# Loading the odd-numbered tiles from ScalarE's DMA queue instead of SyncE's

### Which function is being tuned?

```python
def _gn(v, G=8, eps=1e-5):
    g = v.reshape(B_, G, C_ // G, H_, W_)
    m = jnp.mean(g, axis=(2, 3, 4), keepdims=True)
    s = jnp.var(g, axis=(2, 3, 4), keepdims=True)
    return ((g - m) / jnp.sqrt(s + eps)).reshape(v.shape)
...
Y = None
for i, blocks in enumerate(PARTITIONS):
    Yi = _basis_apply(X, weights[i], blocks, eye_n, ones_n)   # einsum over i, j, c with weights co
    Y = Yi if Y is None else Y + Yi
return Y + jnp.sum(bias)
```

### What does the change do?

SyncE's loop issues the even tiles only. ScalarE issues the odd ones: the first four right after the weights and biases, each later one after the same two waits as before (TensorE and VectorE done with the slot's last tile), in the first two octets behind `keep` of that slot's tile, and the last odd one of each octet behind the copies of `stage_banks`. The small loads that followed tile 7 follow tile 6. Slots, bytes and the order in which the tiles are used are the same.

```diff
--- before.py
+++ after.py
@@ -523,7 +523,7 @@
 
 
             sp.dma_start(const[:, :], const_f32).then_inc(const_in, 16)
-            for t in range(tiles):
+            for t in range(0, tiles, 2):
                 s, out = t % TILE_SLOTS, t - TILE_SLOTS
                 if out >= 0:
                     sp.wait_ge(gram_done, out + 1)
@@ -534,7 +534,7 @@
                         sp.wait_ge(turned, turned_by(out))
                 sp.dma_start(early[:, s * TILE:(s + 1) * TILE],
                              bands[t // tiles_per_band][t % tiles_per_band]).then_inc(v_in[s], 16)
-                if t == TILE_SLOTS - 1:
+                if t == TILE_SLOTS - 2:
                     sp.dma_start(opposite[:, :, :], ins["opposite"]).then_inc(opposite_in, 16)
                     sp.dma_start(dia_in[:, :, :], ins["diagonal"]).then_inc(dia_loaded, 16)
                     sp.dma_start(edge_buf, ins["edge_in"]).then_inc(edge_loaded, 16)
@@ -703,6 +703,18 @@
         def _(act):
             act.dma_start(wt[:, :, :, :].rearrange("p k l o -> p (k l o)"), ins["weights"]).then_inc(weights_in, 16)
             act.dma_start(bias_sb[96:97, :, :].rearrange("p l k -> p (l k)"), ins["biases"]).then_inc(biases_in, 16)
+            def load_odd(t):
+
+                s = t % TILE_SLOTS
+                if t >= TILE_SLOTS:
+                    act.wait_ge(gram_done, t - TILE_SLOTS + 1)
+                    act.wait_ge(summed, t - TILE_SLOTS + 1)
+                act.dma_start(early[:, s * TILE:(s + 1) * TILE],
+                              bands[t // tiles_per_band][t % tiles_per_band]).then_inc(v_in[s], 16)
+
+            for t in range(1, TILE_SLOTS, 2):
+                load_odd(t)
+
             def keep(t):
 
 
@@ -749,7 +761,14 @@
                 if q < turn_octets:
                     for t in range(q * OCTET, (q + 1) * OCTET):
                         keep(t)
+                        if t % 2 and t % OCTET < OCTET - 1:
+                            load_odd(t + TILE_SLOTS)
+                elif q < octets - 1:
+                    for t in range(q * OCTET + 1, (q + 1) * OCTET - 1, 2):
+                        load_odd(t + TILE_SLOTS)
                 stage_banks(q)
+                if q < octets - 1:
+                    load_odd((q + 1) * OCTET - 1 + TILE_SLOTS)
                 if q == turn_octets:
 
                     act.wait_ge(dia_cleared, 1)
```

### What does the profiler show before the change?

How to read it: one execution, slowest core, us unless ns; L and a number is a source line. 1 busy time by engine, 2 the same in 40 slices (tenths; PEclk the granted TensorE clock), 3 DMA queues, 4 the chain that set the end, 5 groups by cost and what they waited for, 6 DMA issues and landing times. The chain is left out here.

```text
span 1012.3 us, 38337 instructions; the slowest of 8 cores (1002.0 to 1012.3 us)
## 1 busy us (share of the span) xinstructions
PE 754.7 (75%) x17197; PEld 639.8 (63%) x17197; DVE 753.1 (74%) x451; ACT 85.5 (8%) x216; POOL 500.1 (49%) x917
## 2 busy tenths in 40 slices
PE   8997766676666776667677777677777779999990
PEld 6897666676666666667666766666666767444440
DVE  2699877887877787878778888787888874477670
ACT  3420000000000000000000000000000011100000
POOL 2188887864655465546554655465546561000000
PEclk9999999999999999999999999999999999799995
DMA  8999999999999999999999999999999999299998
GB/s 273 327 329 332 335 329 327 332 332 336 334 333 334 332 331 335 333 332 334 335 334 330 336 331 335 334 333 333 338 331 329 332 347 325 98 285 323 377 353 326
DMA packets 42755, 329.43 MB, mean 325 GB/s; under 512 B 4866, under 2 KB 5250, under 8 KB 6114
## 3 DMA queue, kind: packets, MB, share of 16 engines
q1 hardware_dynamic: 39024, 295.00, 85.1%
q10 hardware_dynamic: 3698, 34.07, 9.9%
HBM read 295.35 MB, written 33.70 MB: 325 GB/s over the span
## 5 line engine op out<-in xcount | busy, mean ns | idle before, releaser
L1020 PE MATMUL ps<-early 128*64 128x65 f32 x16384 | 577.9, 228 | 224.3 <-PEq L1013 181.0
L837 DVE TENSOR_REDUCE ring_own<-early 128x64 f32<-128x2048 f32 x256 | 582.2, 2287 | 172.9 <-PEq L1014 164.7
L1020 PEld LDWEIGHTS ps<-early 128*64 128x64 f32 x16384 | 543.2, 141 | 259.3 <-issue 258.9
L668 POOL TENSOR_TENSOR col_sum<-col_sum,ring_own 64x64 f32<-64x64 f32 (+7 forms) x544 | 167.4, 308 | 283.3 <-DVE ring_own L837 249.1
L610 POOL TENSOR_TENSOR ring_own<-early,const 32x1024 f32<-32x1024 f32 x64 | 185.6, 2917 | 21.4 <-PEq L1014 10.6
L743 ACT ACTIVATE stage<-ps 128x260 f32<-128x260 f32 x128 | 49.6, 388 | 714.2 <-PE ps L1020 703.0
L846 DVE TENSOR_REDUCE far_sum<-ring_own 32x64 f32<-32x2048 f32 x32 | 72.8, 2276 | 4.0 <-POOL ring_own L610 3.3
L597 POOL TENSOR_TENSOR shared<-shared,stage 128x512 f32<-128x512 f32 x62 | 72.6, 1192 | 0.0
L1217 PE MATMUL ps<-ring_own,mixer 128*128 128x512 f32 x96 | 41.6, 593 | 0.4 <-DVE ring_own L972 0.4
L972 DVE SCALAR_TENSOR_TENSOR ring_own<-ps,row_sum,stage 128x1024 f32<-128x1024 f32 x24 | 29.7, 1279 | 12.7 <-PE ps L1217 12.7
L1217 PE MATMUL ps<-early,mixer 128*128 128x512 f32 x80 | 37.3, 626 | 0.0
(11 more groups left out here) (173 smaller groups left out, 178.8 us busy)
## 6 DMA issues: line engine op xcount, KB each, us to landing
early<-band SPq DMA_DIRECT2D x256, 1032.0 KB, 22.1
strips_out<-ring_own ACTq DMA_DIRECT2D x7, 2048.0 KB, 28.8
ring_own<-strips_in SPq DMA_DIRECT2D x6, 2048.0 KB, 17.7
early<-strips_in SPq DMA_DIRECT2D x5, 2048.0 KB, 26.3
strips_out<-ring_own ACTq DMA_DIRECT2D x8, 1024.0 KB, 20.1
strips_out<-early ACTq DMA_DIRECT2D x4, 2048.0 KB, 31.2
strips_out<-early ACTq DMA_DIRECT2D x4, 512.0 KB, 3.7
const<-const_f SPq DMA_DIRECT2D x1, 838.5 KB, 7.9
```

The source lines that it names most:

```text
L668: last = nc.gpsimd.tensor_tensor(to, to, part_sum[lo:hi, t % sums, h:end], ALU.add)
L837: nc.vector.tensor_reduce(part_sum[:, t % sums].rearrange("p h c -> p c h"), rows_of(s, e), AX.XYZ, ALU.add).then_inc(summed, 1)
L1020: last = mm(regions[lane:lane + WIDE, m // BANK_REGIONS, m % BANK_REGIONS], chunk(i // 2, i % 2, k, False), chunk(i // 2, i % 2, k, True), ...
```

### How long did it take before?

| what | before |
|---|---|
| time, median of 3 runs | 1017.83 us (1016.41 to 1021.19) |
| time of the profiled execution | 1014.19 us |
| its span, slowest core | 1012.3 us |
| spans of the 8 cores | 1002.0 to 1012.3 us |
| TensorE busy | 754.7 us (75%) |
| VectorE busy | 753.1 us (74%) |
| GpSimd busy | 500.1 us (49%) |
| ScalarE busy | 85.5 us (8%) |
| moved by the DMA engines | 329.43 MB, mean 325 GB/s |
| queue q1 (SyncE's loads) | 295.00 MB, 85.1% of 16 engines' span |
| queue q10 (ScalarE's) | 34.07 MB, 9.9% |

### What happened to the run time?

The kernel now needs 0.89% more time.

The changed kernel takes 1025.76 us (median of 12 runs, 1022.70 to 1029.48), the kernel before 1014.43 us on the same chips (12 runs). The ratio is 1.0089, 95% interval 1.0061 to 1.0117: slower by some 9 us. The profiled execution took 1026.95 us, with a span of 1025.1 us on the slowest core, core 6 (1009.7 to 1025.1 us over the cores). Ratios leave disturbed executions out, and each is taken against runs of the kernel before on the same chip, so they are compared here rather than the medians, which lie 11.3 us apart. The intervals are wide, some 2 to 3 us to either side.

What follows compares the result with a forecast made beforehand. The read stage, about 10 to 850 us, was taken as bound by loading. 1017.8 us for the kernel before, minus 10 gained, plus 2 of costs, gave near 1010 us, range 992 to 1024.

Steps and rivals of the forecast that it cites:

- 2 us of costs on the path: Whole kernel: later first tile, ScalarE issue and shared last tiles together were put at 2 us added.
- Half of the idle 0.03 of the DMA share is won, 10 us: Read stage: closing all engine idle time between tiles would give about 20 us; half or less, about 10 us, was counted.
- The first tile lands 4 to 5 us later: Start of read stage: tile 1 runs beside the constants, tile 3 beside tile 0, delaying the first tile 4 to 5 us.
- Loading has eight tiles queued and doesn't run dry: Early read stage: the later first tile costs TensorE work, but loading, with eight tiles queued, continues without running dry.
- The issue on ScalarE, behind its copies, costs nothing: Read stage: issue waits a microsecond or so behind ScalarE's copies, against 22.1 us of loads under way; cost nothing.
- Up to 3 us at the end, as the last odd tiles share with the strip loads: End of read stage: the last odd tiles may share with the strip loads that follow, costing up to 3 us.
- The way to the other side: Read stage: memory sets 333 GB/s, nothing gained, 4.5 and 3 us lost, ending at 1025 us; slower overall had chance 0.19.

### Why was the prediction wrong?

Forecast were 1010 us and a gain. Measured were 1025.76 us, ratio 1.0089 against the kernel before.

The main cause of the outcome is that a read stage bound by its loads got later and no faster. Its last tile sum begins at 837.9 us instead of 830.5 us (medians over the cores). This has two parts, each shown alone to cost something. With only tiles 1, 3, 5 and 7 on the second queue the ratio was 1.0029 (1.0008 to 1.0050): the late start. With only the later odd tiles there it was 1.0042 (1.0013 to 1.0072): the steady stage and its end. Together they would make 1.0071, within the interval of the whole change, 1.0061 to 1.0117; which part is the larger, the intervals don't say. In the profiled executions the last sum was 1.3 and 2.0 us later with one part alone and 7.4 us with both: with one queue the late start was mostly made good by the end of the stage, with two it wasn't. Behind the last sum the median core took 179.7 instead of 175.7 us, beside a lower clock.

In the sum, a gain of 10 us was expected and none came, and 2 us of costs on the path where the whole change, by its ratio, lost 9.

**Half of the idle 0.03 of the DMA share is won, 10 us.** This is the step that failed. It took the engines' idle time between tiles for time in which a second queue moves more bytes. Between 150 and 750 us the share went from 0.972 to 0.976, so a little of the idle time was filled, but a packet of one tile row took 387.0 ns instead of 383.9, 0.8% more, and the rate fell from 333.5 to 332.1 GB/s (medians over the cores). The 341 GB/s of the stretch from 800 to 850 us, on which the gain was sized, belong to a stretch in which strip loads run as well as tile loads, so it was no evidence for what tile loads can reach. That DMAs issued by several engines run on the same 16 DMA engines and interleave, so that only time on the issuing sequencer is saved, is said by the Trainium skill, DMA: Bandwidth & Descriptors, section "Issuing engines are not separate DMA queues". By that rule no gain was to be had, and the trace agrees: 332.1 against 333.5 GB/s.

**The first tile lands 4 to 5 us later.** Right: 16.8 instead of 12.4 us on the slowest cores, 3.6 us in the median of the cores. With the first eight tiles back on one queue it was 12.5 us.

**Loading has eight tiles queued and doesn't run dry.** Wrong, and worth about 3 us: 1.13 MB less had landed by 100 us. Eight tiles last for about 25 us of loading. But TensorE has 4.2 us of work for a tile of the first octet, more than the 3.2 us in which one is loaded, so it starts 4.4 us late and reaches the ninth tile 6.1 us late. Part of the added delay is clock: after the matmuls that it runs on a cleared buffer before any tile is there TensorE idled 4.3 us, not 0.9, and its first 16 transposes took 3.49 instead of 1.94 us. Between 50 and 75 us the slots ran out: the DMA share was 0.88 on the slowest core, against 0.96. The prediction saw TensorE busy 8.7 of 10 us and drew the conclusion for TensorE alone, not for the slots that it frees.

**The issue on ScalarE, behind its copies, costs nothing.** Nothing speaks against it: from 400 to 500 us the share is 0.97 as before, with odd tiles 17.5 us under way in the median.

**Up to 3 us at the end, as the last odd tiles share with the strip loads.** The size is right, the reason another. The last tile landed 5.0 us later (835.0 against 830.0 us), and its sum began 3.0 us after it landed instead of 0.3. With the last two tiles ready at once VectorE, 2.3 us for each, is the one that ends the stage. The same 0.3 us stood where all tiles from the ninth on came from one queue, and 2.2 us where the later odd tiles came from the second. Whether strip loads add to it wasn't tested.

**The way to the other side**, the strongest rival, was put at 1025 us: nothing gained, and the first and the last tiles late by 7.5 us together. Its direction was right. That its time came out is partly luck, since it started from 1017.8 us for the kernel before, which has a median of 1014.43 us over 12 runs; and it left out that the slots run dry and that packets take slightly longer.

**Not foreseen at all: the order of landing and the clock.** Odd tiles overtake the even ones, two tiles become ready at once every 6.4 us, TensorE idles 2 us at a time instead of 1.0 to 1.2, and its granted clock falls to 0.77 to 0.93 through the read stage. It looks like the cause, but with eight short idle matmuls in each gap from the third octet on the clock was back at 0.96 to 0.98, and the ratio was 1.0093 (1.0070 to 1.0115). Where the loads set the pace, slower matmuls are hidden: 4.5 us of work in 6.4. Behind the read stage they aren't: in the profiled execution cores 2 and 3, at 0.79 and 0.77 of the clock, took 94 and 95 us from the last sum to the first strip in `ring_own`, the two cores at full clock 79 us. Neither of them was the slowest core; that one took 85 us there, and 84 us in the kernel before. With the filler the stages behind the last sum were 3.2 us shorter, but the last sum began 3.2 us later, and 2.8 us of that were lost by 100 us already, most of it before any idle matmul ran. So the unchanged ratio doesn't show that the clock costs nothing: some 3 us of it may have been hidden by the filler's own cost.

What stays open: of the 4 us beside the start, some 2 us are the late last sum; why packets of two queues take longer, why a late start isn't made good with two queues, and what the rest is, no run shows. The run meant to part the second queue from the order of landing, half of each tile from each queue, was 20% slower for a reason of its own, packets of 484 ns.

### What carries over to other kernels?

A second queue doesn't speed up loads that already keep the DMA engines busy at 0.97; it changes their order, and with it when the first buffer is complete and how many buffers are left to work through when the last one lands. Before tiles are moved ahead in a second queue, look for the first stage in which the consumer is slower than the loads: a late start there empties the ring of slots an octet later. A clock that falls is a suspect, not a verdict: fill the gaps, see the clock come back, and look at the time, of each stage too, as the filler has its own cost.

### What did the runs show of the hardware?

Longer pauses went with a lower clock at the same load: with waits of 1.0 us in the mean TensorE was granted 0.99 from 200 to 300 us on the slowest core, with 2.0 us ahead of each pair 0.87, though it was busy 72 and 73 of 100 us. Between 100 and 840 us the granted clock fell to half 3 to 7 times on a core of the kernel before, 27 to 35 times with the change, and 4 to 7 times with the idle matmuls that shortened the pauses. That isn't all of the fall: with the change each core also stood at 0.81 for 135 to 237 us. With the first eight tiles back on SyncE the pauses were as long and the falls to half as many (20 to 36), but no core stood at 0.81 and the mean clock was 0.93 to 0.95. What brings the 0.81 is open. TensorE's waits for a tile between 100 and 840 us, before and after (us in total, times, the longest):

```profile
PE ps L1020 <- PEq L1013: 176.4, 172, 2.1
```

```profile
PE ps L1039 <- PEq L1032: 147.1, 75, 4.1
```

Less waiting in total, in less than half as many pieces, the longest twice as long. The second surprise is that a later load on the second queue overtook an earlier one on the first: an odd tile was 17.5 us under way, an even one 21.8 us. The third is the 64-partition load: half tiles from two queues moved 276 GB/s on the median core, where loads of 128 partitions moved 333.
